# Two graph-attention layers and a head-attention layer on eight cores: the first bias and norm vectors loaded as a broadcast, dummy matmuls at the front, new orders

## Chip, cores and metric

The kernel runs on all 8 cores of one Trainium2 chip. The cores work on their own graphs and never talk to each other. The metric is the device time in microseconds (us) of the slowest core, from several executions.

## What is computed

For 32 graphs of 256 nodes with 384 features, `x` passes a graph network of two layers and then one attention layer with 12 heads. Cut to what matters:

```python
h = maximum(layernorm(x), 0)
for l in range(2):                       # on each graph
    m_left, m_right = h @ W_left[l].T, h @ W_right[l].T
    u = where(upper triangle with diagonal, h @ m_left.T, h @ m_right.T) / sqrt(384)
    e = exp(u * adj) * adj
    att = e / (e.sum(2) + 1e-10)
    h = relu(norm(att @ (h @ W_lin[l].T + b_lin[l])) * ln_a[l] + ln_b[l])
x = x + h
h = maximum(layernorm(x), 0)
q, k, v = heads of h @ Wq.T, h @ Wk.T, h @ Wv.T + bv
p = softmax(q @ k.T * scale + 2 * adj)   # rows that are all zero give 0
x = x + (p @ v) @ Wo.T + bo
```

## The kernel before

Each core has 4 graphs, numbered 0 to 3. Every float32 product is made of three products of fp32r parts (hi x hi, hi x lo, lo x hi): ScalarE makes the hi part of a tile by a copy, VectorE or GpSimd (POOL) subtracts it from the tile to get the lo part. For a weight this is the step W: a DMA brings it, ScalarE copies hi, VectorE or POOL makes lo. Weights come in 14 parts. Parts 0 to 5 are left and right of layer 0 by chunk (left 0, right 0, left 1, right 1, left 2, right 2), 6 is lin of layer 0, 7 to 9 are left, right and lin of layer 1, 10 to 13 are q, k, v and o.

The work is cut into steps, and a table for each engine says in which order it does them: `TENSOR_ORDER`, `SCALAR_ORDER`, `VECTOR_ORDER`, `GPSIMD_ORDER`, and `SYNC_ORDER` for the loads and stores on SyncE's queue. An engine does its steps strictly in that order and waits at each for semaphores. In `TENSOR_ORDER` a step is (bank of PSUM, graph, kind, ...). I write G(0,1) for kind G, layer 0, number 1. The kinds on TensorE:

- T: transpose of the normalized block, 3 transposes (line 1120). G: m_left and m_right of one chunk of features, 18 products over 256 columns. H: the lin product, 9 over 384. U: the scores u, 9 over 384. X: attention by h_lin, 6.
- CT, QK, V: the same for the head layer. S: scores of two pairs of head and row block, 2 products. P: transposes of the probabilities, 4. O: p by v, 16 products of 32 rows. Y: the output product.
- B: one vector of 384 numbers copied to all 128 partitions, as a product of a row of ones and the vector (line 1111).

G, H, U, QK, V and Y share line 1068, a helper. On VectorE, G makes g_lo (line 932), T makes hT_lo (line 860), H adds b_lin (line 948), U masks the scores (lines 955, 959), X takes statistics of the result and multiplies by ln_a, N ends the norm with ln_b, LNXa and LNXb are the first layer norm, with LNXp between them, a POW on POOL (line 626 or 633). RES adds the result of the graph network to x. POOL's E and EL, and ScalarE's E and EH, go from the masked scores to att_hi and att_lo. A takes the largest absolute score of a row, to tell rows of zeros; it can stand on VectorE (line 1022) or on ScalarE (line 808). SyncE's ldx loads x, ldan the mask, ldat the transposed adjacency, ldac the plain one, stack (line 561) puts q and k parts in place for S.

The eight vectors (b_lin, ln_a and ln_b of both layers, b_v, b_o) lie in `vecs`. The first three reach one partition by a DMA on ScalarE's queue (step ROW), and three B steps of TensorE with three copies of ScalarE spread them (semaphores row_loaded, row_full, row_ready). The five others come by one broadcast DMA on SyncE (step VEC, line 597, semaphore vec_loaded). TensorE waits for all seven constants (memsets and the identity, made by POOL) and then goes through its order:

```python
            pe.wait_ge(consts, 7)
            for _ in range(WARM):        # WARM = 0
                pe.transpose(banks[7][:, 0:P], ident[:, :], ident[:, :])
            for before, (bank, g, *step) in zip(tenants(), TENSOR_ORDER):
                run(g, tuple(step), before)
```

Its order starts with B0, T(0,0) of graph 0, B1, T(0,1), B2, then T(0,0) and T(0,1) of graph 1, then G(0,0), G(0,1), G(0,2), H(0,0), H(0,1) of graph 0. SyncE's order starts with ldx of graph 0 in two halves, ldx of graph 1, W0, W3, W2, W1, W5, W4, W6, W7, then the masks.

## Time and profile before

| | us |
|---|---|
| median of 3 runs | 248.0 (247.99 to 249.22) |
| the profiled execution | 247.8 |
| its span, slowest core (core 4) | 245.9 |
| spans of the eight cores | 244.1 to 245.9 |

The profile is of one execution on its slowest core. PE is TensorE's matmul side, PEld its weight loads, DVE is VectorE, ACT ScalarE, SP SyncE. A busy share counts an engine as busy while any instruction of it is in flight, so two pipelined products that overlap count once. A duration of a product is longer than the distance to the next one's start; the distance is what the product costs in a row of them. The columns of the timeline are start, duration (us), engine, line, operation, output and inputs, shape, count, and in brackets the idle time of the engine before it and what ended it.

### The profile page before, as it was taken

The page shows a single profiled execution, that of the slowest core. Times are in us where ns is not written, and L with a number is a line of the kernel's source. Part 1 is how long each engine was busy: PE and PEld are TensorE (multiplying, and loading weights), DVE is VectorE, ACT ScalarE, POOL GpSimd, SP SyncE. Part 2 cuts the span into 40 slices and gives each one's busy share as a digit, 9 for nine tenths or more (in the row PEclk, how much of TensorE's full clock was granted, in tenths as well). Part 3 has the DMA queues.
Part 4 walks back from the last instruction along what each step waited for, and adds up shares of the span by engine and source line. Part 5 has one row for each costly group of instructions (what it writes and reads, how often), then busy time and mean ns, then how long its engine had stood idle before and what let it go on. Part 6 is the DMA issues. An engine that isn't in the chain of part 4 may idle for free.

```text
span 245.9 us, 5311 instructions; the slowest of 8 cores (244.1 to 245.9 us)
## 1 busy us (share of the span) xinstructions
PE 234.0 (95%) x1750; PEld 218.7 (89%) x1750; DVE 200.5 (82%) x647; ACT 155.0 (63%) x461; POOL 129.4 (53%) x172
## 2 busy tenths in 40 slices
...
GB/s 174 298 330 307 299 25 1 4 0 145 169 0 3 0 1 3 0 164 54 232 0 4 171 4 181 266 5 0 173 21 205 206 146 199 172 1 237 64 27 103
DMA packets 18940, 27.01 MB, mean 110 GB/s; under 512 B 1377, under 2 KB 15713, under 8 KB 18914
## 3 DMA queue, kind: packets, MB, share of 16 engines
...
HBM read 12.52 MB, written 1.57 MB: 57 GB/s over the span
## 4 chain that ended last, share of the span: by engine, by line
PE 80%; DVE 6%; DMA 4%; issue 4%; ACT 2%; SPq 1%; POOL 1%; DVEq 0%; ACTq 0%; POOLq 0%
PE ps_bank L1068 54%; PE ps_bank L1211 7%; PE ps_bank L1164 4%; PE ps_bank L1232 4%; PE ps_bank L1200 4%; DMA heads_a_qk_stack<-heads_a_qk_parts 3%; PE ps_bank L1120 3%; SPq L561 1%; PE ps_bank L1241 1%; DMA always_residual<-in_x 1%; PE ps_bank L1111 1%; PE ps_bank L1171 1%; DVE layers_a_stats L867 1%; DVE layers_b_g_lo L932 1%; DVE layers_a_g_lo L932 1%
## 5 line engine op out<-in xcount | busy, mean ns | idle before, releaser
L701 POOL TENSOR_TENSOR heads_a_prob<-heads_a_prob,heads_a_row_sum 128x512 f32<-128x512 f32 x31 | 32.2, 1040 | 31.6 <-DVE heads_a_row_sum L1036 31.4
L795 ACT ACTIVATE heads_a_prob<-heads_a_neg_t,heads_a_neg_max 128x256 f32<-128x256 f32 x72 | 35.9, 503 | 4.5 <-PE ps_bank L1211 3.1
L1014 DVE CUSTOM_DVE_ANT_0 heads_a_neg_t<-ps_bank,heads_a_adj_c 128x256 f32<-128x256 f32 x72 | 27.5, 418 | 4.3 <-PE ps_bank L1200 3.7
L753 ACT ACTIVATE layers_a_g_hi<-ps_bank 128x512 fp32r<-128x512 f32 x18 | 10.7, 595 | 19.0 <-PE ps_bank L1068 19.0
L1211 PE MATMUL ps_bank<-always_ident,heads_a_prob 128*128 128x128 f32 x144 | 21.5, 274 | 0.8 <-POOL heads_a_prob L701 0.8
L827 ACT ACTIVATE heads_a_prob_t<-ps_bank 128x512 f32<-128x512 f32 x36 | 20.0, 586 | 0.4 <-PE ps_bank L1211 0.2
L1211 PEld LDWEIGHTS ps_bank<-always_ident,heads_a_prob 128*128 128x128 f32 x144 | 16.7, 140 | 2.6 <-issue 2.2
L686 POOL TENSOR_TENSOR layers_a_h_lin_lo<-layers_a_z,layers_a_h_lin_hi 128x384 fp32r<-128x384 f32 x12 | 11.4, 952 | 13.2 <-ACT layers_a_h_lin_hi L767 13.2
L1200 PE MATMUL ps_bank<-heads_a_qk_stack 128*128 128x256 f32 x72 | 14.8, 303 | 1.5 <-DMA heads_a_qk_stack<-heads_a_qk_parts 1.5
L1068 PE MATMUL ps_bank<-layers_a_hT_hi,layers_a_hi_left 128*128 128x256 f32 x54 | 16.1, 298 | 0.0
L701 POOL TENSOR_TENSOR heads_b_prob<-heads_b_prob,heads_b_row_sum 128x512 f32<-128x512 f32 x12 | 12.5, 1040 | 6.2 <-DVE heads_b_row_sum L1036 6.2
L1068 PE MATMUL ps_bank<-layers_a_hT_hi,layers_a_lo_left 128*128 128x256 f32 x54 | 15.7, 290 | 0.0
L1068 PE MATMUL ps_bank<-layers_a_hT_lo,layers_a_hi_left 128*128 128x256 f32 x54 | 15.6, 290 | 0.0
L1068 PE MATMUL ps_bank<-layers_a_hT_hi,layers_a_hi_right 128*128 128x256 f32 x54 | 15.5, 288 | 0.0
L1068 PE MATMUL ps_bank<-layers_a_hT_lo,layers_a_hi_right 128*128 128x256 f32 x54 | 15.5, 287 | 0.0
L1022 DVE TENSOR_REDUCE heads_a_any_t<-heads_a_neg_t 128x2 f32<-128x512 f32 x23 | 15.5, 676 | 0.0
L1068 PE MATMUL ps_bank<-layers_a_hT_hi,layers_a_lo_right 128*128 128x256 f32 x54 | 15.4, 285 | 0.0
L767 ACT ACTIVATE layers_a_h_lin_hi<-layers_a_z 128x384 fp32r<-128x384 f32 x12 | 6.3, 521 | 14.5 <-DVE layers_a_z L948 14.4
L747 ACT ACTIVATE layers_a_hT_hi<-ps_bank 128x384 fp32r<-128x384 f32 x12 | 5.4, 489 | 14.6 <-PE ps_bank L1120 14.6
L795 ACT ACTIVATION_READ_ACCUMULATOR heads_a_prob<-heads_a_neg_t,heads_a_neg_max 128x1 f32 x72 | 13.9, 192 | 0.0
L1200 PEld LDWEIGHTS ps_bank<-heads_a_qk_stack 128*128 128x128 f32 x72 | 10.7, 190 | 3.2 <-issue 1.7
L932 DVE TENSOR_TENSOR layers_a_g_lo<-ps_bank,layers_a_g_hi 128x512 fp32r<-128x512 f32 x18 | 12.1, 683 | 1.6 <-ACT layers_a_g_hi L753 1.5
(267 smaller groups left out, 907.4 us busy)
## 6 DMA issues: line engine op xcount, KB each, us to landing
...
layers_a_raw_lin<-in_w SPq DMA_DIRECT2D x2, 576.0 KB, 11.6
...
always_vecs<-in_vec SPq DMA_DIRECT2D x1, 960.0 KB, 17.1
...
```

Source lines behind the costliest of these rows:

```text
L686: pool.tensor_tensor(gnn[g].h_lin_lo[:, s, :], gnn[g].h_lin[:, s, :], gnn[g].h_lin_hi[:, s, 0:H].bitcast(F32), ALU.subtract)\
L701: pool.tensor_tensor(pair, pair, scale, ALU.mult).then_inc(prob_ready["pool"].sem(g), 1)
L753: act.activation(gnn[g].g_hi[:, c, :], banks[BANK[g, *step]][:, :], ACT.Copy).then_inc(gnn_hi[l].sem(g), 1)
L795: ins = act.activation(heads[g].prob[:, k % PROB_BUFS, i, :], heads[g].neg_t[:, k % 2, i, :], ACT.Exp, bias=heads[g].neg_max[:, col:col + ...
L827: act.activation(heads[g].prob_t[:, chunk_place(g, c), :, 2 * pr:2 * pr + 2, qb * P:(qb + 1) * P], banks[BANK[g, *step]][:, :].rearrange(" ...
L932: dve.tensor_tensor(gnn[g].g_lo[:, c, :], banks[BANK[g, *step]][:, :], gnn[g].g_hi[:, c, :].bitcast(F32), ALU.subtract).then_inc(gnn_free[ ...
L1014: ins = dve.tensor_tensor_reduce(heads[g].neg_t[:, k % 2, i, :], banks[BANK[g, *step]][:, i * NODES:(i + 1) * NODES], heads[g].adj_c[:, qb ...
L1022: dve.tensor_reduce(heads[g].any_t[:, 2 * k:2 * k + 2], heads[g].neg_t[:, k % 2, :, :], AX.X, ALU.max, apply_absolute_value=True).then_inc ...
L1068: ins = pe.matmul(dst, stationary(a, c), moving(b, c), start=i == 0, stop=i == len(terms) - 1)
L1164: ins = pe.matmul(tile[:, 0:cols], att_parts[a][:, j, col:col + P], lin_parts[b][:, j, 0:cols], start=i == 0, stop=i == len(terms) - 1)
L1200: ins = pe.matmul(tile[:, i * NODES:(i + 1) * NODES], heads[g].qk_stack[:, c % 2, head, 0, col:col + P], heads[g].qk_stack[:, c % 2, head, ...
L1211: ins = pe.transpose(tile[:, col:col + P], heads[g].prob[:, k % PROB_BUFS, i, b * P:(b + 1) * P], ident[:, :])
```

## The change

The ROW and B steps are gone. The first three vectors come by a broadcast DMA on SyncE, as the others do: VEC 0 (three vectors) and VEC 1 (five), each with a semaphore. TensorE now waits only for the first memset, a tile of bf16 ones, and does sixteen dummy products of 256 columns ahead of T(0,0) of graph 0 and five ahead of its G(0,0). All five orders are laid out anew: steps of one graph stand in other places among those of the others, and some move between engines. W1, W10 and W13's lo parts go from VectorE to POOL, W7's from POOL to VectorE. The A steps 1, 4, 8 of graph 0, 0 and 2 of graph 1, 7 of graph 2 and 3 of graph 3 go to ScalarE, A 0 of graph 0 and 1 and 2 of graph 3 to VectorE.

```diff
-WARM = 0
+BUSY = {"T": 16, "G": 5}
...
 TENSOR_ORDER = (
-    (0, 0, "B", 0), (1, 0, "T", 0, 0), (2, 0, "B", 1), (3, 0, "T", 0, 1), (4, 0, "B", 2), (5, 1, "T", 0, 0),
-    (6, 1, "T", 0, 1), (7, 0, "G", 0, 0), (1, 0, "G", 0, 1), (3, 0, "G", 0, 2), (0, 0, "H", 0, 0), (2, 0, "H", 0, 1),
-    (4, 1, "G", 0, 0), (7, 0, "U", 0, 0), (1, 0, "U", 0, 1), (3, 1, "G", 0, 1), (5, 1, "G", 0, 2), (6, 0, "X", 0, 0),
...
 GPSIMD_ORDER = (
-    (0, "LNXp", 0), (0, "LNXp", 1), (1, "LNXp"), (0, "W", 2), (0, "W", 3), (0, "MASK"), (0, "HL", 0, 0), (1, "MASK"),
...
+    (0, "LNXp", 0), (0, "LNXp", 1), (0, "W", 1), (0, "W", 2), (1, "LNXp"), (0, "W", 3), (2, "LNXp"), (0, "MASK"),
...
+    (2, "X", 1, 0), (0, "W", 13), (2, "X", 1, 1), (0, "SC", 2), (1, "CNORM"), (0, "SC", 3), (3, "MASK"),
...
 SYNC_ORDER = (
-    (0, "ldx", 0), (0, "ldx", 1), (1, "ldx"), (0, "W", 0), (0, "W", 3), (0, "W", 2), (0, "W", 1), (0, "W", 5),
-    (0, "W", 4), (0, "W", 6), (0, "W", 7), (1, "ldan"), (0, "ldan"), (0, "ldat"), (0, "W", 8), (0, "W", 10),
-    (1, "ldat"), (2, "ldx"), (0, "W", 9), (0, "VEC"), (0, "W", 11), (0, "W", 12), (3, "ldx"), (0, "W", 13), (2, "ldat"),
-    (2, "ldan"), (0, "ldac"), (0, "stack", 0), (0, "stack", 1), (3, "ldan"), (3, "ldat"), (0, "stack", 2),
...
+    (0, "ldx", 0), (0, "W", 0), (0, "ldx", 1), (0, "W", 1), (1, "ldx"), (0, "W", 2), (0, "W", 4), (0, "W", 3),
+    (0, "W", 6), (0, "W", 5), (2, "ldx"), (0, "W", 7), (0, "VEC", 0), (0, "ldan"), (0, "W", 8), (0, "ldat"),
+    (1, "ldan"), (0, "W", 9), (1, "ldat"), (0, "VEC", 1), (0, "W", 12), (0, "W", 10), (0, "W", 11), (0, "W", 13),
+    (0, "ldac"), (3, "ldx"), (2, "ldan"), (2, "ldat"), (0, "stack", 0), (3, "ldan"), (3, "ldat"), (0, "stack", 1),
+    (0, "stack", 2), (1, "stack", 0), (1, "ldac"), (3, "ldres"), (1, "stack", 1), (1, "stack", 2), (2, "stack", 0),
+    (3, "ldac"), (2, "ldac"), (2, "stack", 1), (3, "stack", 0), (2, "stack", 2), (0, "store"), (3, "stack", 1),
...
-        ident, ones = always.cut("ident", P), always.cut("ones", P)
+        ident, ones = always.cut("ident", P), always.cut("ones", NODES, dt=BF16)
...
+                    part = (slice(0, EARLY), slice(EARLY, VECTORS))[step[1]]
+                    sp.dma_start(vecs[:, part, :].rearrange("p i h -> p (i h)"),
+                                 vec[0:1, part.start * H:part.stop * H].to_broadcast([P, (part.stop - part.start) * H]))\
+                        .then_inc(vec_loaded[step[1]], 16)
...
+            pool.memset(ones[:, :], 1.0).then_inc(consts, 1)
             pool.memset(power[:, 0, :], 0.5).then_inc(consts, 1)
...
-            pool.memset(ones[:, :], 1.0).then_inc(consts, 1)
...
-                    if g <= 1 and l == 0:
-                        dve.wait_ge(row_ready, 1)
-                    elif g <= 1:
-                        dve.wait_ge(vec_loaded, 16)
+                    if g <= 1:
+                        dve.wait_ge(vec_loaded[l], 16)
...
+            def keep_busy(tile, times):
+
+                for _ in range(times):
+                    pe.matmul(tile[:, 0:NODES], ones[:, 0:P], ones[:, :], start=True, stop=True)
+
...
-                if kind == "B":
-                    i = step[1]
-                    pe.wait_ge(row_loaded, 16)
-                    pe.matmul(tile[:, 0:H], ones[0:1, :], vecs[0:1, i, :], start=True, stop=True).then_inc(row_full, 1)
-                elif kind == "T":
+                if kind == "T":
                     _, l, s = step
+                    if step == ("T", 0, 0) and g == 0:
+                        keep_busy(tile, BUSY["T"])
+                        pe.wait_ge(consts, 7)
...
+                    if step == ("G", 0, 0) and g == 0:
+                        keep_busy(tile, BUSY["G"])
...
-            pe.wait_ge(consts, 7)
-
-            for _ in range(WARM):
-                pe.transpose(banks[7][:, 0:P], ident[:, :], ident[:, :])
+            pe.wait_ge(consts, 1)
```

Beyond what the diff above shows of them, the orders now say this. TensorE starts with T(0,0), T(0,1), G(0,0), G(0,1), G(0,2) of graph 0, T(0,0) of graph 1, H(0,0) of graph 0, T(0,1) of graph 1, H(0,1), U(0,0), U(0,1) of graph 0. VectorE's starts with LNXa and LNXb of graph 0, W0, T(0,0), T(0,1), LNXa and LNXb of graph 1, W4, W5, W6, LNXa of graph 2, G(0,0) to G(0,2), W7, T(0,0) of graph 1 and H(0,0). ScalarE's starts with W0, T(0,0), T(0,1), W1, W2, W3, W4, G(0,0), W5, W6.

## Rows read from the trace of the kernel before

**Rows 1.** The page: the span, and the busy time of each engine.

```profile
span 245.9 us, 5311 instructions; the slowest of 8 cores (244.1 to 245.9 us)
...
PE 234.0 (95%) x1750; PEld 218.7 (89%) x1750; DVE 200.5 (82%) x647; ACT 155.0 (63%) x461; POOL 129.4 (53%) x172
```

**Rows 2.** Stretches: length, busy (count) of PE, PEld, DVE, ACT, POOL; PEclk; DMA.

```profile
6.30:12.30 6.00, 5.96 (x16) 3.15 (x17) 4.58 (x13) 3.52 (x9) 2.52 (x5) 1.00 0.97 298
...
126.00:176.00 50.00, 50.00 (x395) 47.60 (x396) 45.01 (x165) 39.94 (x129) 29.70 (x35) 1.00 0.27 90
176.00:225.00 49.00, 46.68 (x391) 42.76 (x393) 43.93 (x197) 46.22 (x167) 29.21 (x33) 1.00 0.46 152
```

**Rows 3.** The chain that ended last (start, us, what): steps B, T, O, P, S.

```profile
7.24 1.57 PE ps_bank L1111 x2
...
63.27 0.66 PE ps_bank L1120 x6
...
143.75 1.00 PE ps_bank L1232 x16
...
145.43 0.44 PE ps_bank L1211 x4
...
148.46 0.24 PE ps_bank L1200 x2
```

**Rows 4.** Timeline of TensorE, 12 to 20.3 us: products of the first three G.

```profile
12.34 0.56 PE L1068 MATMUL ps_bank<-layers_a_hT_hi,layers_a_hi_left 128*128 128x256 f32 x1
...
14.84 0.41 PE L1068 MATMUL ps_bank<-layers_a_hT_hi,layers_a_lo_right 128*128 128x256 f32 x1
...
15.05 0.41 PE L1068 MATMUL ps_bank<-layers_a_hT_hi,layers_a_hi_right 128*128 128x256 f32 x1
...
20.12 0.28 PE L1068 MATMUL ps_bank<-layers_a_hT_hi,layers_a_lo_right 128*128 128x256 f32 x1
...
20.24 0.34 PE L1068 MATMUL ps_bank<-layers_a_hi_lin,layers_a_hT_hi 128*128 128x384 f32 x1
```

**Rows 5.** Timeline, 5.9 to 11 us: from x's second half to hT_lo.

```profile
5.97 0.72 POOL L626 TENSOR_TENSOR layers_a_x_var<-layers_a_x_var,always_power 128x1 f32<-128x1 f32 x1 [0.31 <-DVE layers_a_x_var L907]
...
6.72 0.48 DVE L917 TENSOR_SCALAR layers_a_x_in<-always_residual,layers_a_x_mv,layers_a_x_var 128x384 f32<-128x384 f32 x1 [0.44 <-POOL layers_a_x_var L626]
...
9.68 0.49 ACT L747 ACTIVATE layers_a_hT_hi<-ps_bank 128x384 fp32r<-128x384 f32 x1 [1.50 <-PE ps_bank L1120]
...
10.37 0.55 DVE L860 SCALAR_TENSOR_TENSOR layers_a_hT_lo<-ps_bank,layers_a_hT_hi 128x384 fp32r<-128x384 f32 x1
```

**Rows 6.** DMAs issued at 1.2, 3.6, 5.1, 13.2 us: KB, us to landing.

```profile
always_residual<-in_x SPq DMA_DIRECT2D x1, 192.0 KB, 3.3
...
layers_a_raw_right<-in_w SPq DMA_DIRECT2D x1, 192.0 KB, 5.7
...
layers_a_raw_lin<-in_w SPq DMA_DIRECT2D x1, 576.0 KB, 7.7
...
always_vecs<-in_vec SPq DMA_DIRECT2D x1, 960.0 KB, 17.1
```

**Rows 7.** Line 706, POOL's weight splits: ns min/median/max, first and last start.

```profile
L706 POOL TENSOR_TENSOR layers_a_lo_right<-layers_a_raw_right,layers_a_hi_right x2: 1005/1852/2698, 12.2 to 33.2; 128x384 fp32r<-128x384 f32 x1, 128x1152 fp32r<-128x1152 f32 x1
```

**Rows 8.** Timeline of TensorE at 39.3 us: U(0,0) of graph 1 starts.

```profile
39.34 0.41 PE L1068 MATMUL ps_bank<-layers_b_g_hi,layers_b_hT_hi 128*128 128x384 f32 x1 [0.97 <-DVE layers_b_g_lo L932]
```

**Rows 9.** Waits of TensorE: for whom, us in total, times, longest.

```profile
PE ps_bank L1200 <- DMA heads_a_qk_stack<-heads_a_qk_parts: 1.5, 2, 1.2
...
PE ps_bank L1068 <- DVE layers_a_g_lo L932: 0.9, 1, 0.9
```

**Rows 10.** Timeline, 28.9 to 33 us: graph 0's masked scores, then att_lo.

```profile
28.90 0.56 DVE L955 TENSOR_TENSOR layers_a_att<-ps_bank,layers_a_mask 128x384 f32<-128x384 f32 x1 [0.19 <-PE ps_bank L1068]
...
31.58 1.43 POOL L680 TENSOR_TENSOR layers_a_att_lo<-layers_a_att,layers_a_att_hi 128x256 fp32r<-128x256 f32 x2
```

**Rows 11.** Line 808, step A on ScalarE: ns min/median/max, first and last start.

```profile
L808 ACT ACTIVATE heads_a_unused<-heads_a_neg_t x26: 401/405/418, 116.1 to 204.1; 128x256 bf16<-128x256 f32 x26
L808 ACT ACTIVATION_READ_ACCUMULATOR heads_a_unused<-heads_a_neg_t x26: 186/190/197, 116.5 to 204.4; 128x1 f32 x26
```

More of the change, by code:

```diff
@@ L88 @@
 TENSOR_ORDER = (
[38 rows of a table removed]
[37 rows of a table added]
 )
 SCALAR_ORDER = (
[34 rows of a table removed]
[34 rows of a table added]
 )
 VECTOR_ORDER = (
[L165 removed]
[47 rows of a table removed]
+    (0, "LNXa", 0), (0, "LNXa", 1), (0, "LNXb", 0), (0, "LNXb", 1), (0, "W", 0), (0, "T", 0, 0), (0, "T", 0, 1),
[46 rows of a table added]
 )
 GPSIMD_ORDER = (
[L215 removed]
[17 rows of a table removed]
+    (0, "LNXp", 0), (0, "LNXp", 1), (0, "W", 1), (0, "W", 2), (1, "LNXp"), (0, "W", 3), (2, "LNXp"), (0, "MASK"),
[18 rows of a table added]
 )
 SYNC_ORDER = (
[L235 to L241 removed]
[3 rows of a table added]
+    (0, "ldac"), (3, "ldx"), (2, "ldan"), (2, "ldat"), (0, "stack", 0), (3, "ldan"), (3, "ldat"), (0, "stack", 1),
+    (0, "stack", 2), (1, "stack", 0), (1, "ldac"), (3, "ldres"), (1, "stack", 1), (1, "stack", 2), (2, "stack", 0),
+    (3, "ldac"), (2, "ldac"), (2, "stack", 1), (3, "stack", 0), (2, "stack", 2), (0, "store"), (3, "stack", 1),
+    (3, "stack", 2), (1, "store"), (2, "store"), (3, "store", 0), (3, "store", 1),
 )
@@ L412, in build @@
         banks = [ctx.enter_context(nc.psum_tensor(f"ps_bank{i}", [P, 512], F32)) for i in range(8)]
-        row_loaded = ctx.enter_context(nc.semaphore("row_loaded"))
-        row_full = ctx.enter_context(nc.semaphore("row_full"))
-        row_ready = ctx.enter_context(nc.semaphore("row_ready"))
-        vec_loaded = ctx.enter_context(nc.semaphore("vec_loaded"))
+        vec_loaded = [ctx.enter_context(nc.semaphore(f"vec_loaded{i}")) for i in range(2)]
         weight_loaded = [ctx.enter_context(nc.semaphore(f"weight_loaded_{k}_{c}")) for k, c in PARTS]
@@ L659, in run @@
                     if g == 0:
-                        pool.wait_ge(vec_loaded, 16)
+                        pool.wait_ge(vec_loaded[1], 16)
                     pool.wait_ge(c_normed.sem(g), c_normed.at(g, NB))
@@ L726, in run @@
                 kind = step[0]
-                if kind == "ROW":
-                    act.dma_start(vecs[0:1, 0:EARLY, :].rearrange("p i h -> p (i h)"), vec[0:1, 0:EARLY * H])\
-                        .then_inc(row_loaded, 16)
-                elif kind == "B":
-                    i = step[1]
-                    act.wait_ge(row_full, i + 1)
-                    act.activation(vecs[:, i, :], banks[BANK[g, *step]][:, 0:H], ACT.Copy).then_inc(row_ready, 1)
-                elif kind == "W":
+                if kind == "W":
                     k = step[1]
```

14 lines of the change are left out of this document (2 added, 12 removed), and 267 rows, old and new, of tables (GPSIMD_ORDER, SCALAR_ORDER, TENSOR_ORDER, VECTOR_ORDER).

## The prediction

> **What bounds the kernel now.** I read the page's busy shares first: TensorE is busy 95% of the span [rows 1]. A busy TensorE isn't always a TensorE at its pace, so I read its pace next. A product over 256 columns starts 0.12 us after the one before it in the warm part of the program (20.12 to 20.24), and 0.21 us after it at the front (14.84 to 15.05) [rows 4]. 256 columns in 0.21 us is the 1.2 GHz level, 0.12 us the 2.4 GHz level; the column with the granted clock reads 1.00 in both, so the level is read from the spacing. Steps at full pace cost: six transposes 0.66 us, so T (three) 0.33; P 0.44, S 0.24, O 1.00 [rows 3]; G (18 products) 18 x 0.12 = 2.16. Laying these costs along TensorE's order and holding the starts against it, nearly all the steps after the first G run back to back at that pace. What is lost is lost at few places: everything ahead of the first G, which starts at 12.34 and whose first fourteen products run at half pace; one wait of 0.97 at 39.34 for VectorE's g_lo of graph 1 [rows 8]; one of 0.9 near 126 for that of graph 3, and 1.5 for the stacking DMAs late [rows 9]. So TensorE is the bound, and what is taken off its queue before 12.3 us comes off the end, as long as nothing behind it becomes late.
>
> **The front: matmuls removed.** Each B is a float32 product that takes 1.57 us of TensorE [rows 3]; three stand among the first transposes, 4.7 us. All of 4.7 isn't gained, as other inputs are late next. I follow the longest of them.
> - Second half of x. It was the second transfer and is the third now (first W0 is put ahead of it). DMA lands in the order asked: 384 KB had landed at 1.2 + 3.3 = 4.5, 1536 KB at 3.6 + 5.7 = 9.3, 2496 KB at 5.1 + 7.7 = 12.8, and 7424 KB at 13.2 + 17.1 = 30.3 [rows 6]. That is 240, 274 and 281 KB a us. With 576 KB asked up to it, it lands at 4.5 + 192/240 = 5.3. Before, it was normalized at 7.20, 2.7 after its landing, some 0.4 of it spent on the first half's chain [rows 5]; I take 2.3, so 7.6 (at worst 8.0).
> - Then T, ScalarE's hT_hi 0.49 and VectorE's hT_lo 0.55 [rows 5] with three handovers of some 0.1: 0.33 + 0.49 + 0.55 + 0.3 = 1.7. G(0,0) starts at 9.3 in place of 12.34 (9.1 to 10.2).
> - Its weights. ScalarE copies W1 after hT_hi, to 9.0; the subtraction now stands on POOL, 1.0 to 1.2 each [rows 7]: W1 at 10.2, needed at 9.3 + 9 x 0.12 = 10.4. W2 at 11.3, needed 11.5. Ahead of W3 stands graph 1's LNXp, a POW like the 0.72 of [rows 5] and a smaller one, 0.9 together: W3 at 13.4, needed at 12.55. TensorE waits 0.85. W4 and W5 on VectorE (landed by 9.3 and 12.8 by the same rates) are in time.
> - So the three G's end at 9.3 + 6.5 + 0.85 = 16.6, against 20.24 [rows 4]. Graph 1's two T (0.66) stood ahead of them and stand behind now. Gain 20.24 - 16.6 - 0.66 = **3.0** us. Without the wait for W3 it would be 3.8, with x and T01 late by 0.9 it is 2.1.
>
> **The dummy matmuls.** No bf16 product of this kind is in the trace. I bound one by 0.12 (full pace) and by 0.41, the whole duration of one product at half pace [rows 4], and take the half-pace spacing 0.21. Sixteen are 3.4 us from about 1.0 (a POOL memset, the first now): done by 4.5 where the first transposes ended at 7.24 [rows 3]. At 0.41 they end at 7.6, still ahead of T(0,1). The five ahead of G run from 8.0 to 9.1 while the hT_lo is made (at 0.41 to 10.0, 0.7 lost). I cost them at nothing: the wait for x hides them. What they bring: fourteen products at half pace lost 14 x 0.09 = 1.3 us, and T(0,1) at half pace 0.3 (twice its 0.33). Worked through with half pace for another fourteen products, G starts at 9.6, and the G's end near 17.5 instead of 16.6, as the wait for W3 hides the rest: the clock is worth **0.9** of the 3.0 above.
> TensorE was busy 5.96 of 6.00 us from 6.3 to 12.3 with transposes and the B products, and was still at the 1.2 GHz level at 15.05 [rows 2, 4]. The Trainium skill, "TensorE: Matmul & The Clock Gate", Part 4 on the transpose mode, says that transposes don't count as activity for the clock gate; the trace agrees as far as that stretch goes. By that rule the level won by the sixteen could be lost again among the waits and transposes up to 9 us; that case is the second rival.
>
> **The vectors.** b_lin, ln_a and ln_b of layer 0 come as a 576 KB transfer. 4032 KB are asked up to it: 12.8 + 1536/281 = 18.3. Its first reader is VectorE's add of H(0,0), which stands behind W6, graph 2's stats, three g_lo and W7, so at some 21: no cost, 3 us of cover. Behind it in SyncE's order stand graph 0's mask and the later weights, each some 2 us (576/281) later; W8 and W9 are read first for G and H of layer 1, near 39. The three ACT copies go from ScalarE, which is no bound there. Bounds -0.3 to +1; I take 0.
>
> **The orders.** Graph 1's g_lo (chunk 2) now stands ahead of X(0,1) in VectorE's order, not behind: the 0.97 wait [rows 8] goes, I take **0.9** (0 to 1). The wait near 126 came as POOL's queue stood before graph 3's mask; now SyncE asks for it ahead of the second stack, and QK(0,2), V(0,1) and others stand between: -0.9. In turn only P3, S7, S8, CT1, O0 and S9 stand between graph 3's U(0,1) and X(0,0): 0.44 + 3 x 0.24 + 0.33 + 1.00 = 2.5 us. For graph 0 the way from VectorE's mask product (28.90) to the end of att_lo took 4.1 [rows 10], and X's att_lo terms come 0.7 after its start: a new wait of 4.1 - 2.5 - 0.7 = 0.9. The two cancel. In SyncE's queue graph 3's mask and adj_tr now stand ahead of stack(0,1): they wait for U(1,1) and E(1,1) of graph 2, and S(0,4), which needs that stack, comes some 15 us of products after that U. Graph 3's ldac stands ahead of graph 2's and of stack(2,1): it waits for RES(3,1), which VectorE does eight steps ahead of the QK(2,1) that the stack needs anyway. The last Y products change places with O(2,1), the same work, and their two stores come closer together, 0 to 0.2. W1, W10 and W13 move from VectorE to POOL and W7 the other way; seven A steps move to ScalarE, three from it. The other waits I leave as they are; TensorE was idle 49.0 - 46.7 = 2.3 us in the stretch from 176 to 225 [rows 2], 1.5 of it for the stacking DMAs [rows 9], so a new layout can bring 2.5 or take as much.
>
> **Sum.** 3.0 + 0.9 = 3.9. The profiled execution took 247.8 us (span 245.9): 243.9. It stands 0.2 below the median 248.0, so the forecast is **244.1**.
>
> **Rivals.**
> - *More is won later.* The new orders shorten the late waits as well: up to 2.5, or the W3 wait is not there: 3.9 + 2.5 = 6.4, 241.6. For it: there is more work of TensorE between QK(2) and S(8) of each graph now, by its order. Against: ScalarE is 94% busy there, 46.2 of 49.0 [rows 2].
> - *The clock isn't raised, or falls again* (the dummies don't do what they are for): 0.9 less, 245.0. For it: the stretch 6.3 to 12.3.
> - *Part is handed back.* A wait at graph 3's X with VectorE and POOL crowded, 2 us and not 0.9, and 1 more where S to P is nearer: 3.9 - 2.1 = 1.8, 246.2.
> - *ScalarE becomes the bound, slower.* The A steps moved to it cost 2 x (0.405 + 0.190) = 1.19 each [rows 11]. All seven on the path from 126 to 225: 8.3 us, 252.4; it is slower than before by what can be told (1.24 us, 0.5%) as soon as 5.1 of these lie on the path, over four of seven. For it: 46.2 of 49.0 us busy [rows 2]. Against: just two of the seven and two of the three that leave lie there; the others fall where 39.9 of 50.0 are used.
>
> **Chances.** Forecast (242.9 to 245.4 by its own bounds) 0.48; more won 0.20; clock 0.09; part handed back 0.15, half of it still faster by over 0.5%; ScalarE 0.06; the vectors or another load late 0.02. 0.5%, 1.24 us, is about what a measurement of this kernel can tell from no change. Faster: 0.48 + 0.20 + 0.09 + 0.07 = 0.84; same 0.08; slower 0.08. The range leaves out the upper third of the handing back and ScalarE, and the far end of more won: 241.0 to 247.3.
>
> **What would show it.** Right: G(0,0) starts at 9.1 to 10.2 and its products are 0.12 apart; the third G ends near 16.6; one wait under 1 us inside G(0,1) for POOL's lo_right; no wait of VectorE for the vectors; TensorE's waits behind 40 us sum to about what they are now. Wrong: products 0.21 apart after 9.3 (clock); TensorE idle near graph 3's X by over 2; ScalarE over 96% busy after 126 with TensorE waiting for the prob tiles; a load of over 20 us to landing that something waits for.

## The result and the profile after

The changed kernel takes 249.3 us (median of 20 runs, 248.21 to 250.92) where the kernel before takes 248.4 (20 runs, 247.46 to 249.22): ratio **1.0039**, interval 1.0022 to 1.0057. It is slower by 1.0 us, less than the half per cent that the chances were cut at. Forecast were 244.1. The profiled execution took 248.6.

The page, answering to [rows 1]:

```profile
span 246.4 us, 5351 instructions; the slowest of 8 cores (244.1 to 246.4 us)
...
PE 234.5 (95%) x1765; PEld 219.7 (89%) x1765; DVE 199.6 (81%) x641; ACT 157.6 (64%) x474; POOL 130.5 (53%) x174
```

TensorE is as busy as it was: 4.7 us of B products are gone, and the dummies put 4.8 (3.52 + 1.27) in their place. A busy share doesn't tell the one from the other. The timeline of TensorE at the front of the slowest core (core 2), answering to [rows 4]:

```profile
1.16 3.52 PE L1059 MATMUL ps_bank<-always_ones 128*128 128x256 bf16 x16 [1.16 <-POOL always_power L708]
8.03 1.74 PE L1107 MATMUL ps_bank<-always_ident,layers_a_x_in 128*128 128x128 f32 x6 [3.35 <-DVE layers_a_x_in L906]
9.56 1.27 PE L1059 MATMUL ps_bank<-always_ones 128*128 128x256 bf16 x5
10.94 0.58 PE L1053 MATMUL ps_bank<-layers_a_hT_hi,layers_a_hi_left 128*128 128x256 f32 x1
...
14.52 0.37 PE L1053 MATMUL ps_bank<-layers_a_hT_lo,layers_a_hi_right 128*128 128x256 f32 x1
14.73 0.28 PE L1053 MATMUL ps_bank<-layers_a_hT_hi,layers_a_lo_right 128*128 128x256 f32 x1
```

The sixteen dummies run 0.22 apart and end at 4.7, TensorE then idles 3.35 us for x, G(0,0) starts at 10.94 (forecast 9.3), and its products stand 0.21 apart up to 14.7. The chain says why the start is late (start, us, what):

```profile
1.70 4.80 DMA always_residual<-in_x
...
6.53 0.57 DVE always_pre_stats L892
...
7.50 0.40 DVE layers_a_x_in L906
...
8.03 1.75 PE ps_bank L1107 x6
```

x's second half lands at 6.51 on this core (5.10 to 6.92 over the eight), not at 5.3. VectorE's order has its statistics (LNXa 1) ahead of the first half's LNXb 0, so not even T(0,0) can run before. VectorE, same stretch, and ScalarE's first copy, of W0:

```profile
3.47 0.56 DVE L892 BATCH_NORM_STATS2 always_pre_stats<-always_residual 128x6 f32<-128x384 f32 x1 [3.47 <-DMA always_residual<-in_x]
...
6.53 0.56 DVE L892 BATCH_NORM_STATS2 always_pre_stats<-always_residual 128x6 f32<-128x384 f32 x1 [2.09 <-DMA always_residual<-in_x]
...
7.41 0.47 DVE L906 TENSOR_SCALAR layers_a_x_in<-always_residual,layers_a_x_mv,layers_a_x_var 128x384 f32<-128x384 f32 x1
8.33 0.48 DVE L906 TENSOR_SCALAR layers_a_x_in<-always_residual,layers_a_x_mv,layers_a_x_var 128x384 f32<-128x384 f32 x1 [0.45 <-POOL layers_a_x_var L622]
```

```profile
4.93 0.52 ACT L727 ACTIVATE layers_a_hi_left<-layers_a_raw_left 128x384 fp32r<-128x384 f32 x1 [2.86 <-DMA layers_a_raw_left<-in_w]
```

The three first loads, 192 KB each, are there at 3.47, 4.93 and 6.53: 1.5 and 1.6 us apart.

The granted clock, in windows of core 2 (columns as in [rows 2]; here PEclk does show the two levels, 1.00 and 0.50), and the clock of two cores over the span:

```profile
6.50:8.00 1.50, 0.00 (x0) 0.00 (x1) 1.28 (x4) 0.00 (x0) 0.43 (x1) 0.96 0.96 247
8.00:9.50 1.50, 1.47 (x6) 1.14 (x7) 0.98 (x3) 0.49 (x1) 0.30 (x1) 0.50 0.87 247
...
12.50:14.00 1.50, 1.50 (x9) 1.50 (x9) 0.46 (x2) 0.31 (x1) 1.38 (x4) 0.50 0.99 295
14.00:15.00 1.00, 1.00 (x8) 1.00 (x8) 1.00 (x2) 0.00 (x0) 0.77 (x1) 0.65 1.05 313
...
core 2: 246.4 us, clock 0.986
...
core 6: 244.1 us, clock 1.000
```

Before T(0,0), with TensorE idle, the 2.4 GHz level was granted; from 8 to past 14 it was 1.2 GHz. Five cores (0, 2, 3, 4, 5) show this fall, at 0.986 over the span; on cores 1, 6 and 7 the level rose later and stayed. Core 6, where x's second half landed first (5.10), has three half-pace products in the G's, and it is the shortest. On core 4 the level was lost between 6.5 and 8.0, where no product and no transpose ran; its T(0,0) starts at 8.32:

```profile
6.50:8.00 1.50, 0.00 (x0) 0.00 (x0) 1.11 (x4) 0.00 (x0) 0.13 (x1) 0.74 0.86 247
...
8.32 1.74 PE L1107 MATMUL ps_bank<-always_ident,layers_a_x_in 128*128 128x128 f32 x6 [3.98 <-DVE layers_a_x_in L906]
```

Later, two steps of VectorE that take 0.29 and 0.15 us in the median took as long as the weight split beside them on POOL (VectorE and POOL, around 54 and 118 us):

```profile
54.20 2.67 POOL L702 TENSOR_TENSOR always_lo_q<-always_raw_q,always_hi_q 128x1152 fp32r<-128x1152 f32 x1
...
54.28 2.74 DVE L946 TENSOR_TENSOR layers_a_att<-layers_a_att 128x128 f32<-128x128 f32 x1
...
117.70 2.68 POOL L702 TENSOR_TENSOR always_lo_o<-always_raw_o,always_hi_o 128x1152 fp32r<-128x1152 f32 x1
...
117.74 2.65 DVE L1021 SCALAR_TENSOR_TENSOR heads_a_row_sum<-heads_a_any_t,heads_a_row_sum 128x2 f32<-128x2 f32 x1
```

TensorE meets that behind them, in its timeline and in its waits (for whom, us, times, longest; [rows 9]):

```profile
58.10 0.36 PE L1053 MATMUL ps_bank<-layers_a_hT_hi,layers_a_hi_left 128*128 128x256 f32 x1 [0.84 <-DVE layers_a_hT_lo L849]
...
128.41 0.52 PE L1160 MATMUL ps_bank<-always_ident,always_c_norm 128*128 128x128 f32 x3 [0.82 <-POOL always_c_norm L651]
```

```profile
PE ps_bank L1107 <- DVE layers_a_x_in L906: 3.4, 1, 3.4
PE ps_bank L1189 <- DMA heads_a_qk_stack<-heads_a_qk_parts: 1.9, 2, 1.7
```

The waits of [rows 8] and for g_lo in [rows 9] are gone. Where the time went, stage by stage: I added up TensorE's steps at the full-pace prices of [rows 3, 4] in its order, on every core, with B and dummies at nothing, and took the sum from the time at which a step starts or ends. That is the time lost by then; the mean of eight cores, in us (half: products of the three G that stand over 0.16 us apart; both counted and summed from the timelines). Two columns are no losses: the first is the plain start of G(0,0), the last the mean span. The rows are of one execution each, rounded to 0.1.

```
kernel            G(0,0)  3rd G  half  G(1,0)  graph 0's  graph 1's  graph 2's  end    span
                  starts  ends         of gr.0  first S    first S    first S           mean
before            12.1    12.1   10.5  13.3    13.4       13.8       14.5       19.2   244.5
changed           10.7    11.6   12.9  11.7    12.8       14.8       15.7       20.2   245.5
a_nodummy         10.6    12.1   20.5  12.1    13.2       15.3       15.9       21.3   246.7
a_xfirst           8.9     9.7    9.6   9.7    10.8       12.8       13.7       18.0   243.3
a_wback           10.9    11.1    6.5  11.2    11.2       12.5       13.7       17.9   243.3
b_bcast           11.5    11.8   14.1  13.0    13.2       13.8       14.3       18.6   243.9
b_wpool           12.2    12.3   12.0  13.5    13.6       15.2       15.7       20.4   245.7
a_both             8.8    10.2   10.9  10.2    10.3       11.5       12.7       17.1   242.5
a_both_nodummy     8.9    10.5   20.6  10.5    10.6       11.8       12.5       18.3   243.7
a_both_t24         8.8    10.1    5.0  10.1    10.2       11.4       12.0       16.4   241.8
a_t24             10.5    11.7   14.5  11.7    12.8       14.8       15.6       20.2   245.5
a_both_t24_g10     8.9    10.3    4.9  10.4    10.6       11.8       12.5       17.3   242.6
b_front_t24        9.4    15.2   22.4  16.5    18.4       19.1       20.2       24.1   249.4
b_front2_t24       9.1     9.6    4.1  11.0    12.5       13.0       14.2       18.1   243.4
```

Read the first two rows: 0.5 gained in the front, 1.2 more at the wait near 39, then 1.0 given back between 40 us and graph 0's first S, and 1.6 by graph 1's. That leaves 1.0 lost, which is the result.

### The profile page after: what moved, and what is told of

Read it like the earlier page. It is cut to its first block, busy times and chain, and to the rows that moved or that the text cites. A ratio compares the mean times of both kernels' runs of the same rounds, so it can differ in the third digit from the quotient of the medians.

```text
span 246.4 us, 5351 instructions; the slowest of 8 cores (244.1 to 246.4 us)
## 1 busy us (share of the span) xinstructions
PE 234.5 (95%) x1765; PEld 219.7 (89%) x1765; DVE 199.6 (81%) x641; ACT 157.6 (64%) x474; POOL 130.5 (53%) x174
## 4 chain that ended last, share of the span: by engine, by line
PE 72%; DVE 10%; DMA 5%; issue 4%; POOL 2%; ACT 2%; SPq 2%; DVEq 0%; ACTq 0%; POOLq 0%
PE ps_bank L1053 49%; PE ps_bank L1200 6%; PE ps_bank L1153 5%; PE ps_bank L1221 4%; DMA heads_a_qk_stack<-heads_a_qk_parts 3%; PE ps_bank L1189 3%; PE ps_bank L1107 3%; DMA always_residual<-in_x 2%; DVE heads_a_neg_t L999 2%; SPq L557 2%; DVE heads_a_row_sum L1021 1%; PE ps_bank L1230 1%; ACT heads_a_prob L784 1%; PE ps_bank L1160 1%; POOL heads_a_prob L697 1%
## 5 line engine op out<-in xcount | busy, mean ns | idle before, releaser
L784 ACT ACTIVATE heads_a_prob<-heads_a_neg_t,heads_a_neg_max 128x256 f32<-128x256 f32 x72 | 35.9, 505 | 3.6 <-PE ps_bank L1200 3.0
L816 ACT ACTIVATE heads_a_prob_t<-ps_bank 128x512 f32<-128x512 f32 x36 | 20.6, 591 | 0.8 <-PE ps_bank L1200 0.7
L1200 PE MATMUL ps_bank<-always_ident,heads_a_prob 128*128 128x128 f32 x144 | 20.9, 273 | 0.0
L682 POOL TENSOR_TENSOR layers_a_h_lin_lo<-layers_a_z,layers_a_h_lin_hi 128x384 fp32r<-128x384 f32 x12 | 11.2, 940 | 10.2 <-ACT layers_a_h_lin_hi L756 10.2
L1189 PE MATMUL ps_bank<-heads_a_qk_stack 128*128 128x256 f32 x72 | 14.3, 302 | 1.9 <-DMA heads_a_qk_stack<-heads_a_qk_parts 1.9
L1053 PE MATMUL ps_bank<-layers_a_hT_hi,layers_a_lo_right 128*128 128x256 f32 x54 | 15.5, 288 | 0.0
L689 POOL TENSOR_TENSOR layers_a_std<-layers_a_mean_var,always_power 128x1 f32<-128x1 f32 x12 | 6.6, 549 | 16.8 <-DVE layers_a_mean_var L861 16.8
L797 ACT ACTIVATE heads_a_unused<-heads_a_neg_t 128x256 bf16<-128x256 f32 x36 | 14.6, 410 | 0.7 <-DVE heads_a_neg_max L999 0.6
## 6 DMA issues: line engine op xcount, KB each, us to landing
layers_a_raw_lin<-in_w SPq DMA_DIRECT2D x2, 576.0 KB, 13.2
```

The lines of the kernel that those rows point to most:

```text
L682: pool.tensor_tensor(gnn[g].h_lin_lo[:, s, :], gnn[g].h_lin[:, s, :], gnn[g].h_lin_hi[:, s, 0:H].bitcast(F32), ALU.subtract)\
L784: ins = act.activation(heads[g].prob[:, k % PROB_BUFS, i, :], heads[g].neg_t[:, k % 2, i, :], ACT.Exp, bias=heads[g].neg_max[:, col:col + ...
L797: ins = act.activation(heads[g].unused[:, i, :], heads[g].neg_t[:, k % 2, i, :], ACT.Abs, accum_out=heads[g].any_t[:, col:col + 1])
L816: act.activation(heads[g].prob_t[:, chunk_place(g, c), :, 2 * pr:2 * pr + 2, qb * P:(qb + 1) * P], banks[BANK[g, *step]][:, :].rearrange(" ...
L1053: ins = pe.matmul(dst, stationary(a, c), moving(b, c), start=i == 0, stop=i == len(terms) - 1)
L1189: ins = pe.matmul(tile[:, i * NODES:(i + 1) * NODES], heads[g].qk_stack[:, c % 2, head, 0, col:col + P], heads[g].qk_stack[:, c % 2, head, ...
```

## The experiments

The ratios are to the kernel before, run beside each.

**a_nodummy.** The dummies left out of the changed kernel.

```diff
-BUSY = {"T": 16, "G": 5}
+BUSY = {"T": 0, "G": 0}
```

> The changed kernel without its 21 dummy products. Theory: the sixteen raise the clock while TensorE waits for x and it is lost again before G (granted 0.50 from 7.9 to 14.7 us on core 2), so they bring nothing: within 0.4 us of the changed kernel's 249.3, and the first three G's end within 0.4 us of 18.7 on the mean core. Rival: they do shorten the stretch at half pace; then this kernel is 0.9 us slower, 250.2.

Measured: 249.9, ratio 1.0097 (1.0074 to 1.0119). Against 1.0039 the dummies bring 0.6%, 1.4 us, and the theory that they do nothing here falls. In the table only 0.5 of it is there by the third G, and 0.2 at graph 2's first S; the other 0.9 comes behind that, where TensorE's waits for the stacking DMAs near 210 us grow from 1.1 to 1.8 on the mean core. Why they grow without dummies no run tells. The half-pace products rise from 12.9 to 20.5; on core 2, two G's long, 16.35 and 16.56 being the first at the full pace:

```profile
8.15 1.74 PE L1107 MATMUL ps_bank<-always_ident,layers_a_x_in 128*128 128x128 f32 x6 [8.15 <-DVE layers_a_x_in L906]
11.06 0.58 PE L1053 MATMUL ps_bank<-layers_a_hT_hi,layers_a_hi_left 128*128 128x256 f32 x1 [1.17 <-DVE layers_a_hT_lo L849]
...
16.35 0.38 PE L1053 MATMUL ps_bank<-layers_a_hT_hi,layers_a_hi_left 128*128 128x256 f32 x1
16.56 0.29 PE L1053 MATMUL ps_bank<-layers_a_hT_lo,layers_a_hi_left 128*128 128x256 f32 x1
```

**a_xfirst.** Both halves of graph 0's x ahead of the first weight.

```diff
 SYNC_ORDER = (
-    (0, "ldx", 0), (0, "W", 0), (0, "ldx", 1), (0, "W", 1), (1, "ldx"), ...
+    (0, "ldx", 0), (0, "ldx", 1), (0, "W", 0), (0, "W", 1), (1, "ldx"), ...
```

> The changed kernel with the two halves of graph 0's x first on SyncE's queue again, W0 behind them. Theory: the second half's landing (4.7 to 6.8 us) is what starts TensorE 1.7 us later than before; it lands at 4.5, T(0,0) starts at 6.1 in place of 7.7, and 1.0 to 1.5 us come off: 248.0. Rival: the weights that it pushes back take its place (W1 at 8 to 9 us), G(0,0) starts no earlier than 10.3: 249.3.

Measured: 246.7, ratio 0.9955 (0.9940 to 0.9971). One place in SyncE's order is worth 0.8%. T(0,0) starts at 6.1 on the mean (7.8 in the changed kernel), G(0,0) at 8.9. On core 2:

```profile
6.45 0.52 PE L1107 MATMUL ps_bank<-always_ident,layers_a_x_in 128*128 128x128 f32 x3 [1.95 <-DVE layers_a_x_in L906]
...
9.18 0.58 PE L1053 MATMUL ps_bank<-layers_a_hT_hi,layers_a_hi_left 128*128 128x256 f32 x1
```

**a_wback.** W10 and W13 back from POOL to VectorE.

```diff
 VECTOR_ORDER = (
...
-    (0, "U", 1, 1), ... (2, "G", 1, 2),
+    (0, "U", 1, 1), (0, "W", 10), ... (2, "G", 1, 2), (0, "W", 13),
...
 GPSIMD_ORDER = (
...
-    ... (0, "W", 10), ... (2, "X", 1, 0), (0, "W", 13), (2, "X", 1, 1),
+    ... (2, "X", 1, 0), (2, "X", 1, 1),
```

> The changed kernel with the lo parts of W10 and W13 on VectorE again (behind U(1,1) of graph 0 and G(1,2) of graph 2) and not on POOL. Theory: VectorE's 0.15 to 0.7 us instructions with two SBUF inputs take 2.7 us beside POOL's 2.67 us weight split; these two stalls make TensorE's waits of 1.0 near 56 and 1.0 near 127 us: both go, 247.3 to 248.0. Rival: the waits have another cause and stay, 249.3 or more, as VectorE has 4 us more of work.

Measured: 246.3, ratio 0.9947 (0.9930 to 0.9963). Both waits of TensorE are gone; the loss between G(1,0) and graph 0's first S falls from 1.1 to nearly nothing, that up to graph 1's from 2.0 to 1.3. The rest of the gain, 0.5 in the front, comes with fewer half-pace products in this run, which the edit doesn't explain. The split takes VectorE 1.35 us, half of POOL's 2.67, and the masked add stays short (line 946: ns min/median/max):

```profile
L946 DVE TENSOR_TENSOR layers_a_att<-layers_a_att x12: 291/293/769, 25.4 to 165.0; 128x128 f32<-128x128 f32 x12
```

**b_wpool.** The same from the other side: the kernel before, and of the change only W10 and W13 on POOL.

```diff
 GPSIMD_ORDER = (
...
-    ... (1, "EL", 0, 1), ... (2, "X", 1, 0),
+    ... (1, "EL", 0, 1), (0, "W", 10), ... (2, "X", 1, 0), (0, "W", 13),
```

> The kernel before, all its orders and its front, but with W10's and W13's lo parts moved from VectorE to POOL (behind EL(0,1) of graph 1 and X(1,0) of graph 2). Theory: an instruction of VectorE with two SBUF inputs that starts beside POOL's 2.67 us split waits until that is done; 1 to 2 us slower than before where TensorE's next step hangs on it, ratio 1.003 to 1.008, and at least one short instruction of VectorE of over 2 us in the trace. Rival: it was the new orders' lack of cover and not the move: ratio 1.000 or below, as VectorE has 4 us less to do.

Measured: 249.1, ratio 1.0053 (1.0036 to 1.0070). Here only W13 met a short VectorE step and held it for long; beside the last of W10 the masked add took 0.76. Between graph 0's first S and graph 1's 1.6 us are lost in place of 0.4. VectorE's one-column step and POOL's split on core 6, then TensorE:

```profile
118.04 2.68 POOL L707 TENSOR_TENSOR always_lo_o<-always_raw_o,always_hi_o 128x1152 fp32r<-128x1152 f32 x1
...
118.71 2.02 DVE L881 SCALAR_TENSOR_TENSOR layers_a_rstd<-layers_a_std,layers_a_eps_sum 128x1 f32<-128x1 f32 x1
...
123.33 0.63 PE L1212 MATMUL ps_bank<-always_ident,heads_a_prob 128*128 128x128 f32 x4 [1.09 <-ACT heads_a_prob L817]
```

118.71 + 2.02 is 120.73, and 118.04 + 2.68 is 120.72: the short step ends as the long one does.

**b_bcast.** The orders of the kernel before, of the change only the vectors: B and ROW gone, two broadcasts, no dummies.

```diff
 TENSOR_ORDER = (
-    (0, 0, "B", 0), (1, 0, "T", 0, 0), (2, 0, "B", 1), (3, 0, "T", 0, 1), (4, 0, "B", 2), (5, 1, "T", 0, 0),
+    (1, 0, "T", 0, 0), (3, 0, "T", 0, 1), (5, 1, "T", 0, 0),
...
 SYNC_ORDER = (
-    ... (0, "W", 7), ... (0, "W", 9), (0, "VEC"), ...
+    ... (0, "W", 7), (0, "VEC", 0), ... (0, "W", 9), (0, "VEC", 1), ...
```

> The kernel before with its own orders, and only the B and ROW steps taken away and the first three vectors loaded by broadcast behind W7; no dummy products. Theory: the front is worth something by itself and the new orders give it back: G(0,0) starts at 9.6 to 10.2, 1.5 to 2.5 us come off the end: 246.4 against 248.4 before. Rival: without B the weights and x bound the front and the later steps absorb the rest: 248.0 or more.

Measured: 246.8, ratio 0.9968 (0.9944 to 0.9991). 4.7 us of products leave and 0.8 are won, where the theory had 1.5 to 2.5; G(0,0) starts at 11.5 and not at 9.6 to 10.2. Graph 1's T stand ahead of G(0,0) in this order and wait for their own x; the B's had covered it (TensorE, core 2):

```profile
10.72 1.54 PE L1108 MATMUL ps_bank<-always_ident,layers_b_x_in 128*128 128x128 f32 x6 [2.73 <-DVE layers_b_x_in L907]
11.91 0.56 PE L1054 MATMUL ps_bank<-layers_a_hT_hi,layers_a_hi_left 128*128 128x256 f32 x1
```

**a_both, a_both_nodummy, a_both_t24.** a_xfirst and a_wback together, with 16 and 5 dummies, with none, and with 24 and 5.

```diff
-BUSY = {"T": 16, "G": 5}
+BUSY = {"T": 24, "G": 5}
```

> The changed kernel with both repairs: x's two halves first on SyncE's queue, and W10 and W13 split on VectorE. Theory: the two are of different places and add up; each gave 0.8 to 0.9% against the changed kernel, so the ratio to the kernel before is 1.0039 - 0.0084 - 0.0092 = 0.986, some 244.5. Rival: the earlier front meets the same waits behind it and part is absorbed: 0.991 or more.

Measured: 246.0, ratio 0.9931 (0.9909 to 0.9953): 2.7 us below the changed kernel, less than the two gains added (2.1 and 2.3). The theory (0.986) missed, the rival (0.991 or more) holds. By the third G the table has 1.4 won over the changed kernel, where a_xfirst alone has 1.9: cores 2 and 3, the slowest, lose the clock (24 to 27 half-pace products), and cores 5 to 7, which keep it, now wait 0.4 to 1.1 for W2 and 0.5 to 0.7 for W3. Which of the two costs more wasn't measured.

> The same without the dummy products. Theory: with x there at 4.5 us the level won by the dummies is kept for a larger part of G than in the changed kernel, so they are worth 1.0 us here (0.4%), at least the 0.6% that they showed in the changed kernel against none; fourteen to twenty-five products of the first G's at half pace here. Rival: the gain of 0.6% seen there came by chance of the cores' phases: both kernels within 0.2%.

Measured: 247.1, ratio 0.9960 (0.9939 to 0.9981). With x early the sixteen dummies bring 0.3%, and the intervals touch. The table again has the gain behind graph 2's first S (1.2 at the end, 0.3 by the third G).

> Both repairs, and 24 dummy products ahead of T(0,0) and not 16, so that TensorE isn't idle from 4.7 us to 6.1. Theory: the idle stretch of 1.3 to 3 us is what the level is lost in; with no idle stretch the clock is not granted 0.50 again on any core before G, fewer than five products of G at half pace, 0.3 to 0.6 us less than with 16. Rival: the transposes and the gap before G count as idle as well, and the level falls as often; or eight more at half pace (1.7 us) delay T(0,0): no gain, or 0.5 us worse.

Measured: 244.7, ratio **0.9878** (0.9851 to 0.9905), the best here and faster than both kernels, by 1.3 us against sixteen dummies where the theory had 0.3 to 0.6. On core 3 the dummies now end 0.3 us ahead of T(0,0), and in the profiled execution (246.2, the longest of the five behind the ratio) seven cores of eight keep the higher level through all the G's. Core 3, the slowest, loses it at 15.5, behind two waits for POOL's splits. In the other four executions no core's clock is under 0.997 over its span, and they take 244.0 to 244.8; in a_both every execution has at least one core at 0.986 or 0.993. On the mean core only 0.1 of the gain is there by the third G, since the waits for W2 and W3 (1.1 us in place of 0.6) take back what the clock gives; 0.6 more comes between the first S of graph 1 and of graph 2.

```profile
1.16 4.76 PE L1059 MATMUL ps_bank<-always_ones 128*128 128x256 bf16 x24 [1.16 <-POOL always_power L708]
6.19 0.52 PE L1107 MATMUL ps_bank<-always_ident,layers_a_x_in 128*128 128x128 f32 x3 [0.28 <-DVE layers_a_x_in L906]
...
9.17 0.39 PE L1053 MATMUL ps_bank<-layers_a_hT_hi,layers_a_hi_left 128*128 128x256 f32 x1 [1.05 <-DVE layers_a_hT_lo L849]
...
13.05 0.39 PE L1053 MATMUL ps_bank<-layers_a_hT_hi,layers_a_hi_left 128*128 128x256 f32 x1 [1.10 <-POOL layers_a_lo_left L702]
...
15.04 0.38 PE L1053 MATMUL ps_bank<-layers_a_hT_hi,layers_a_hi_right 128*128 128x256 f32 x1 [0.65 <-POOL layers_a_lo_right L702]
...
15.53 0.41 PE L1053 MATMUL ps_bank<-layers_a_hT_hi,layers_a_hi_right 128*128 128x256 f32 x1
```

**a_t24.** 24 dummies in the changed kernel itself, x late as it is.

> The changed kernel with 24 dummies ahead of T(0,0) in place of 16, nothing else. Theory (the 2.4 GHz level is lost again because TensorE idles over 3 us between the sixteenth dummy and T(0,0)): the dummies end near 6 in place of 4.7, the idle time before T(0,0) at 7.7 falls below 2 us, the level is kept through G(0,0) on most cores, at most 6 half-pace products on the mean where the changed kernel had 12.9: 0.7 to 1.0 us less than the changed kernel, 248.5, ratio to the kernel before 1.000 (0.998 to 1.002). Rival (the level is lost whatever stands ahead, since transposes alternate with waits): no change, 249.3, ratio 1.004, 12 or more half-pace products.

Measured: 249.5, ratio 1.0038 (1.0015 to 1.0062), as without the eight more. My theory missed. Half-pace products: 2 and 3 on cores 0 and 6, 13 to 27 on the other six. With x late, eight more dummies left six cores with a fall of the level, at 7.5 to 10.1 where the changed kernel has 7.2 to 8.5.

**a_both_t24_g10.** a_both_t24 with 10 dummies ahead of G(0,0) in place of 5.

> Both corrections (both halves of x first, W10 and W13 back on VectorE), 24 dummies ahead of T(0,0) and 10 ahead of G(0,0) in place of 5. Theory: TensorE stands idle 0.6 to 1.1 us ahead of G(0,0) in the version with five, five more dummies at 0.12 fit in this gap and make the level safer on the core that lost it: no core over 5 half-pace products, the slowest core's span as the others' (242.2), 244.3 in all, ratio to the kernel before 0.986. Rival: the five more end behind the hT_lo, or the loss comes from the waits for the weights inside the G's, and nothing is gained: 244.7 to 245.2, with a core that still loses the level near 15.5.

Measured: 246.0, ratio 0.9900 (0.9866 to 0.9935), no better than with five. One core in eight (core 7) again loses the level in the front, at 14.8, in the waits for W2 and W3 (1.27 and 0.66); the slowest core of this execution, core 1, loses it only at 207.8. The waits inside the G's are the likelier cause of the first: core 3 of a_both_t24 and core 7 here have the longest of their runs. It isn't shown, as core 5 of a_both keeps the level behind 1.09 and 0.65. A front without these waits wasn't tried; in b_front2_t24 below, where they are shorter (at most 0.46 and 0.61), all eight cores keep it through the G's.

**b_front_t24, b_front2_t24.** The orders of the kernel before behind a new front (no B, broadcasts, x first, graph 1's T behind G(0,1) and G(0,2), VectorE's W0 and two T ahead of graph 1's norm, 24 and 5 dummies). The first leaves W1 as a late load that VectorE splits behind graph 1's norm; the second takes the loads and POOL's W1 and W2 as in the changed kernel with x first. The diff is the second's; SyncE's loads up to W5 stand as the expectation has them.

```diff
 TENSOR_ORDER = (
-    (1, 0, "T", 0, 0), (3, 0, "T", 0, 1), (5, 1, "T", 0, 0), (6, 1, "T", 0, 1), (7, 0, "G", 0, 0), (1, 0, "G", 0, 1),
+    (1, 0, "T", 0, 0), (3, 0, "T", 0, 1), (7, 0, "G", 0, 0), (1, 0, "G", 0, 1), (5, 1, "T", 0, 0), (3, 0, "G", 0, 2),
+    (6, 1, "T", 0, 1),
...
-    (1, "LNXb"), (0, "T", 0, 1), (0, "W", 1), (0, "W", 4),
+    (1, "LNXb"), (0, "W", 4),
...
-    (0, "LNXp", 0), (0, "LNXp", 1), (1, "LNXp"), (0, "W", 2), (0, "W", 3),
+    (0, "LNXp", 0), (0, "LNXp", 1), (0, "W", 1), (0, "W", 2), (1, "LNXp"), (0, "W", 3),
```

> The orders of the kernel before, but with a front of the new kind: no B, two broadcasts, both halves of x first, graph 1's x behind W3, graph 1's two T behind G(0,1) and G(0,2), 24 and 5 dummies. Theory (the front is worth 3 us where it is free of the late x, and the rest of the new orders brings 1.2 at 39 us and no more): G(0,0) starts at 8.9 to 9.3, lost time by its last G about 10.1 (12.1 before), the wait of 1.0 at 39 us stays: 1.5 to 2 us less than the kernel before, ratio 0.993 (0.991 to 0.996), a little above the version of the new orders with the same front and 24 dummies (0.988). Rival (the new orders matter as a whole): the gain of the front is eaten by waits of the old orders, ratio 0.997 or more, as with the old orders and graph 1's T ahead (0.997).

Measured: 252.9, ratio 1.0193 (1.0166 to 1.0221), where the theory had 0.993. G(0,0) starts at 9.4 and stops after nine products, for W1, and what follows runs at half pace:

```profile
9.78 0.39 PE L1054 MATMUL ps_bank<-layers_a_hT_hi,layers_a_hi_left 128*128 128x256 f32 x1 [1.45 <-DVE layers_a_hT_lo L850]
...
15.30 0.58 PE L1054 MATMUL ps_bank<-layers_a_hT_hi,layers_a_hi_right 128*128 128x256 f32 x1 [4.19 <-DVE layers_a_lo_right L888]
```

> The orders of the kernel before with the whole front of the corrected changed kernel: the loads as x, x, W0, W1, x of graph 1, W2, W4, W3, W6, W5, then W1 and W2 on POOL ahead of graph 1's LNXp, no B, broadcasts, graph 1's two T behind G(0,1) and G(0,2), 24 and 5 dummies. Theory (a front pays if each input of G(0,0) is early, W1's lo part too): the wait of 4.2 us inside G(0,0) of the first try is gone, G(0,0) starts at 8.7 to 9.2, lost time by the last G of graph 0 10 to 10.5 (12.1 before, 15.2 in the first try), the wait of 1.0 at 39 us stays, ratio to the kernel before 0.992 (0.990 to 0.995). Rival (the old orders behind the front don't bear the later loads and the new order of T): waits of over 1 us before 0S0, ratio 0.998 or more.

Measured: 247.8, ratio 1.0006 (0.9982 to 1.0031). The front does what the theory says, 2.5 us are won by the third G, more than in any other kernel here. But the lead is down to 0.9 at graph 0's first S and 1.1 at the end, and in the time nothing of it can be told from no change. The rival was right: steps that had slack before now wait. TensorE, core 6:

```profile
110.90 0.71 PE L1190 MATMUL ps_bank<-heads_a_qk_stack 128*128 128x256 f32 x4 [1.92 <-DMA heads_a_qk_stack<-heads_a_qk_parts]
```

## Why the prediction was wrong

3.9 us were forecast as gained, and 1.0 was lost. By the table, 2.5 of the 4.9 between them are missing by the third G (x's landing, T's way to G, the clock), 1.0 goes at W10's split and 1.6 between the first S of graph 0 and of graph 1, 0.7 of it won back by a_wback; the wait near 39 gave 0.3 more than forecast.

**The landing of x's second half** failed first. I read "384 KB had landed at 4.5, so 240 KB a us" and put 576 KB at 5.3. It landed at 6.51 on the slowest core. The three first loads became usable 1.5 and 1.6 us apart, 192/1.55 = 124 KB a us; my 240 was read off transfers of core 4 that landed between 4.5 and 9.3. The other cores of the kernel before had the sign: the second transfer landed at 4.2 on the mean of eight and the third, 384 KB, at 7.4, which is 121 KB a us; core 4's, at 6.12, was the earliest of the eight. Why they come slower no run tells. a_xfirst shows the cost of the place: 1.9 us by the third G, 0.8% in the time.

**"T, hT_hi, hT_lo: 1.7"** was mis-sized: from the end of LNXb 1 (8.33 + 0.48 = 8.81) to G(0,0) it took 10.94 - 8.81 = 2.1 on core 2. The 2.3 from landing to normalized held (8.81 - 6.51). All six transposes stood behind the same x, as LNXb 0 is queued behind LNXa 1 on VectorE, and they ran at half pace (1.74 for 0.66). I had T(0,0) done long before. So G(0,0) started at 10.9, outside 9.1 to 10.2. With x early (a_xfirst, a_both) it starts at 8.8 to 8.9 on the mean, ahead of my 9.3.

**The clock: "dummies cost nothing and are worth 0.9".** They cost nothing. They are worth 1.4 by a_nodummy, but only 0.5 of it in the front, where I had 0.9: I had put all G products at 0.12. The level was lost at 7.2 to 8.5 on five cores and was still missing behind G(0,0): the second rival (the clock falls again) was right in its mechanism. [rows 2] had the sign of it. The Trainium skill, "TensorE: Matmul & The Clock Gate", Part 4, says transposes don't count as activity. That isn't what took the level on core 4, which lost it while TensorE idled, before its first transpose (windows above), nor in b_front_t24, where all eight cores lost it between 12.0 and 14.0, inside the wait of 3.7 to 4.8 us for W1. And a_both_t24, with the same transposes after at most 0.6 us of idle time, keeps it on seven cores. Idle time alone can take the level; what transposes add no run tells apart.

**The wait for W3, 0.85**, shows in the changed kernel only on core 6, the one at full pace, as 0.52; elsewhere the products are late enough for it. In a_both_t24 it is there on every core, as 0.5 to 0.7 for W3, with up to 1.10 for W2. Together: the three G's, forecast to gain 20.24 - 16.6 - 0.66 = 3.0, gained 20.24 - 19.16 - 0.66 = 0.4 on the slowest core and 0.5 on the mean of eight.

**"W1, W10 and W13 to POOL"**, named in the prediction without a price, is the step that turned a small gain into a loss. W10 and W13 each hold a short VectorE instruction for up to 2.7 us; a_wback wins 1.0 and 0.7 by undoing it, b_wpool loses 1.3 by doing it alone. It stood in the trace of before, beside the very split whose 2698 ns I read in [rows 7] (POOL and VectorE, kernel before, 33 us):

```profile
33.20 2.70 POOL L706 TENSOR_TENSOR layers_a_lo_right<-layers_a_raw_right,layers_a_hi_right 128x1152 fp32r<-128x1152 f32 x1 [0.19 <-ACT layers_a_hi_right L738]
```

```profile
33.48 2.45 DVE L856 TENSOR_SCALAR layers_a_x_var<-layers_a_x_mv 128x2 f32<-128x2 f32 x1
```

Two numbers for each partition took VectorE 2.45 us, up to the end of POOL's split (35.9). The Trainium skill, "SBUF — State Buffer", section "Who interferes with whom", has the rule: VectorE and GpSimd share a port pair, and an instruction of VectorE with two SBUF inputs, or in a mode that uses both its ports, waits for a whole GpSimd instruction that started first. The trace agrees in each pair shown: POOL starts 0.04 to 0.67 us ahead and both end within 0.2. VectorE instructions that read PSUM and one SBUF tile weren't held: those beside POOL's split at 39.8 in the changed kernel took their usual 0.54.

**The vectors, cost 0**, held: VEC 0 landed at 21.8 and not at 18.3, and nothing waited for it. **The wait at 39, worth 0.9,** held, with 1.2. **The wait near 126** went, and its substitute at graph 3's X was smaller than my 0.9: X(0,0) starts 0.63 behind the start of S9, where an S costs 0.24, so 0.4 on every core; the W13 wait took its place. Another 0.9 is lost between the first S of graph 0 and of graph 1 even in a_wback (1.3, where before has 0.4), and no run tells whose it is.

**ScalarE, the rival on the other side,** wasn't it: the windows 126 to 176 and 176 to 225 have it at 41.9 and 46.5 us, 1.9 and 0.3 more than in [rows 2], and TensorE's waits name it nowhere. The slower side came from VectorE and POOL, which I had no rival for.

```profile
126.00:176.00 50.00, 49.04 (x378) 45.69 (x377) 42.06 (x160) 41.88 (x140) 29.61 (x38) 1.00 0.28 88
176.00:225.00 49.00, 46.60 (x383) 42.48 (x382) 45.27 (x198) 46.48 (x170) 30.64 (x33) 1.00 0.49 160
```
